# A two-layer attention and feed-forward kernel: all loops written out, and the order of work at the start of the tail changed

## The chip, the cores and the metric

The kernel runs on one core of a Trainium2 chip. A core has TensorE (PE), VectorE (DVE), ScalarE (ACT), GpSimd (POOL) and SyncE (SP, which issues the DMAs here). They run their own instruction streams in order and meet at semaphores. The metric is the time of one execution on the device, in microseconds; lower is better.

## The reference, cut to what matters

x is 2048 rows by 512, all float32. There are 16 query heads of 32 columns and one key and value head that all share.

```
h   = layernorm(x)                          # (x - mean) / sqrt(var + 1e-5), no weights
qkv = h @ w_attn.T                          # 512 + 32 + 32 columns
q, k turned by cos and sin of the position
att = softmax(q k' / sqrt(32)) v            # per head, over all 2048 keys
x1  = x + layernorm(att @ w_out.T)
z   = layernorm(x1) @ (weight * scale[:, None]).T + bias
out = x1 + layernorm(z)
```

## The kernel before, in words

Rows are handled as 16 tiles of 128. Every matrix product that needs float32 precision is made of three products of a rounded part (`_hi`) and a remainder (`_lo`); the remainder is a subtraction on DVE or POOL and the rounded part a copy on ACT.

**First stage** (`slots_a`, `span` over NQB + 1 chunks of four tiles). Per tile: statistics on DVE, norm on ACT, transposes on PE, the qkv product (24 matmuls), the turn by cos and sin on DVE (L716, L719) and POOL (L441), transposes of q and k back, their two parts taken by ACT and DVE.

**Attention** (`turn`, TURNS = 6 turns of QBUFS = 3 groups, the last with one). A group g (16 of them, 0 to 15) is four heads of one block of 512 queries. On PE the order of its work is written out in the string STEPS: 64 score matmuls (s, L922), 64 matmuls for the row maxima of the next group (u, L867), 16 sums of probabilities times v (w, L931) and 6 totals of the denominators (t, L942). DVE reduces the maxima (L676) and, in the midst of the group, takes the reciprocals of the last group's denominators in four parts (`invert`, L747). ACT does the exponentials (L609). POOL adds the probabilities of up to three key chunks (`add_chunks`, L320 and L325). At the end of a group PE transposes the negated maxima (L910), ACT and DVE take their two parts, and SP copies them into the operand of the next group (`fill_max`, L377); the first score of that group waits for this copy (L965).

**Tail** (`slots`, SLOT_CHUNKS = 5 chunks of four slots). In slot s PE does the four transposes of tile s-3 (L831), the first projection y of tile s (12 matmuls, L841, `pair_ps[.., 0:E]`) and the second projection z of tile s-3 (12 matmuls). y of tile s waits until ACT has normed y of tile s-2 (`y_normed`, L1006), since there are two rooms. Statistics are those of y (k = 1, tile s-1), of x1 (k = 2, tile s-2) and of z (k = 3, tile s-4). x1 is an addition on POOL (L498), and out another (L503). For the last group (15), DVE does four reciprocals and the product with o (`invert`, `finish`) at the start of slot 0 and the low part (`finish_lo`) at the start of slot 1, ahead of the first statistics (L794 to L799). SP reads what group 15 gave only for the copies of slots 12 to 15 (L411).

**Loops.** `span` (L246) writes out the first `first` and the last `last` passes of a body and puts those between into a hardware loop (`Fori`), where the index is a register. With its arguments: PE, ACT and DVE loop over passes 1 and 2 of the first stage, POOL over passes 1 to 3; every engine but SP loops over turns 1 to 4 of the attention (groups 3 to 14), SP over turns 1 to 3; in the tail all but SP loop over passes 1 to 3 (slots 4 to 15) and SP over 2 and 3. Groups 0, 1, 2 and 15 stand written out.

`wffn_lo` is taken by DVE ahead of slot 0 (L785 to L788), when ACT has made `wffn_hi` from the weight that POOL has scaled (L464). z of tile 0 waits for it (L1016).

Of the kernel before, what the change touches and what calls it, by code (L numbers as in the profile page):

```python
# [33 lines left out]
NQB = T // QB  # L34
# [46 lines left out]
def build(nc, x, w_qkv_t, w_out_t, w_ffn_t, ffn_scale, ffn_bias, cos, sin, eye, out):  # L81
# [3 lines left out]
    with ExitStack() as ctx:  # L85
# [159 lines left out]

        def span(eng, first, last, end, body, start=0):  # L246

            first = max(first, start)
            for i in range(start, first):
                body(i)  # L250
            if end - last > first:
                with eng.Fori(first, end - last) as i:
                    body(i)
            for i in range(max(first, end - last), end):
                body(i)
# [5 lines left out]

        LAST_SLOT = 0

# [77 lines left out]
        def _(sp):  # L341
# [18 lines left out]

            span(sp, 2, 0, NQB, reload, start=1)
            sp.dma_start(wout[:], w_out_t.rearrange("(k p) n -> p k n", p=P)).then_inc(wout_loaded, 16)
# [36 lines left out]

            span(sp, 1, 2, TURNS, turn)  # L400
            sp.dma_start(wffn[:], w_ffn_t.rearrange("(k p) n -> p k n", p=P)).then_inc(e_loaded, 16)
# [19 lines left out]

            span(sp, 2, 2, SLOT_CHUNKS + 1, slots)
            for s in stored:
# [4 lines left out]
        def _(pool):  # L428
# [18 lines left out]

            span(pool, 1, 0, NQB, slots_a)

# [36 lines left out]
            pool.wait_ge(q_turned, TILES)  # L486
            span(pool, 1, 1, TURNS, turn)

# [16 lines left out]

            span(pool, 1, 1, SLOT_CHUNKS, slots)


        @block.scalar
        def _(act):  # L510
# [47 lines left out]

            span(act, 1, 2, NQB + 1, slots_a, start=-1)
            act.wait_ge(wout_loaded, 16)  # L560
# [53 lines left out]

            span(act, 1, 1, TURNS, turn)
            act.wait_ge(scaled, KE)
# [3 lines left out]
            def slots(j):  # L620
                for u in range(4):
                    s = 4 * j + u
                    if isinstance(s, int) and s == LAST_SLOT + 1:
                        round_att(NG - 1)
# [23 lines left out]

            span(act, 1, 1, SLOT_CHUNKS, slots)


        @block.vector
        def _(dve):
# [71 lines left out]

            span(dve, 1, 2, NQB + 1, slots_a, start=-1)

# [55 lines left out]

            span(dve, 1, 1, TURNS, turn)
            dve.wait_ge(wffn_split, 1)  # L785
            dve.wait_ge(pv_done, NG * KC - TAIL)
            wait_sums(dve, NG - 1, sum_of(KC - TAIL - 1))
            split_lo(wffn_lo[:], wffn[:], wffn_hi[:], wffn_split)  # L788


            def slots(j):
                for u in range(4):
                    s = 4 * j + u
                    if isinstance(s, int) and s == LAST_SLOT:  # L794
                        for part in range(INV_PARTS):
                            invert(NG - 1, part)
                        finish(NG - 1)
                    if isinstance(s, int) and s == LAST_SLOT + 1:
                        finish_lo(NG - 1)  # L799
                    if has(s - 1):  # L800
                        dve.wait_ge(y_done, s)
                        statistics(1, (u - 1) % 4, pair_ps[:, (u - 1) % 2, 0:E], stat_e[0])
                    if has(s - 2):
                        dve.wait_ge(x1_ready, s - 1)
                        statistics(2, (u - 2) % 4, x1[:, (u - 2) % 4, :], stat_e[1])
                    if has(s - 1):
                        coefficients(1, (u - 1) % 4, std_e[0], inverse_e[0], coef_e[0], s)
                    if has(s - 2):
                        coefficients(2, (u - 2) % 4, std_e[1], inverse_e[1], coef_e[1], s - 1)
                    if has(s - 3):  # L810
                        r = (u - 3) % 2
                        dve.wait_ge(x2T_hi_ready, s - 2)
                        split_lo(x2T_lo[:, r, :], turn_ps[:, r, :], x2T_hi[:, r, :], x2T_ready)
                    if has(s - 4):
                        dve.wait_ge(z_done, s - 3)
                        wait(dve, zn_ready, s - 4)
                        nc.vector.tensor_tensor(zb[:, u % 2, :], pair_ps[:, u % 2, E:2 * E], bias_b[:],
                                                ALU.add).then_inc(z_biased, 1)
                        dve.wait_ge(z_biased, s - 3)
                        statistics(3, u, zb[:, u % 2, :], stat_e[2])  # L820
                        coefficients(3, u, std_e[2], inverse_e[2], coef_e[2], s - 3)

            span(dve, 1, 1, SLOT_CHUNKS, slots)


        @block.tensor
        def _(pe):
# [76 lines left out]

            span(pe, 1, 2, NQB + 1, slots_a, start=-1)

# [79 lines left out]

            span(pe, 1, 1, TURNS, turn)
            for c in range(KC - PV_LAG, KC):
                weighted_sum(NG - 1, c)
            for i in range(SUMS - LATE_TOTALS, SUMS):  # L990
                total(NG - 1, i)


            pe.wait_ge(wout_split, 2)

            def slots(j):
                for u in range(4):
# [6 lines left out]
                    if has(s):  # L1004
# [15 lines left out]

            span(pe, 1, 1, SLOT_CHUNKS, slots)

# [33 lines left out]
```

## Time and profile before

| | us |
|---|---|
| median of 3 runs (lowest, highest) | 1115.96 (1114.41, 1116.95) |
| the profiled execution | 1115.68 |
| its span, first to last instruction | 1113.9 |
| PE busy in the span | 1066.1 (96%) |
| DVE, POOL, ACT busy | 849.6, 831.2, 652.2 |
| mean granted TensorE clock | 0.975 |

Start times are in us from the start of the span; L12 is line 12 of the kernel. A row of the timeline gives start, duration (of all instructions merged into it), engine, line, operation, output<-inputs and how many; idle time of the engine ahead of it and what ended that follow in brackets. The chain of waits is followed back from the last instruction; its rows are start, length and what the time went to, with "issue" for time in which the engine waited for nothing that the profile shows. A row of the windows gives a stretch, its length, the busy time of PE, PE's weight loads (PEld), DVE, ACT and POOL with their counts, the granted clock of TensorE (1.00 is 2.4 GHz, 0.50 is 1.2 GHz), the share of DMA and GB/s.

### The profile page before, as it was taken

How to read it: one execution, taken by the hardware profiler on the slowest of the kernel's cores; microseconds unless marked ns; L12 is line 12 of the kernel's file. 1: busy time of each engine (PE TensorE's matmuls, PEld its weight loads, DVE VectorE, ACT ScalarE, POOL GpSimd, SP SyncE). 2: the span in 40 equal slices, each digit the busy share in tenths (PEclk: the TensorE clock that was granted, in tenths of full speed). 3: DMA queues.
4: the chain of work that ended last, by engine and by line, in shares of the span. 5: the costliest groups of instructions: out<-in, count | busy, mean ns of one | idle time of the engine just before them, and what ended most of it. 6: DMA issues, size and time to landing. Idle time of an engine off the chain costs nothing.

```text
span 1113.9 us, 19768 instructions
## 1 busy us (share of the span) xinstructions
PE 1066.1 (96%) x5856; PEld 580.5 (52%) x5856; DVE 849.6 (76%) x1484; ACT 652.2 (59%) x1257; POOL 831.2 (75%) x261
## 2 busy tenths in 40 slices
PE   5999899999999999999999999999999999997995
PEld 5994444444454545454545454544454444336884
DVE  6989877878787878687878687877787787346885
ACT  5540356666666656466657565756575666745654
POOL 1431298989798989698989698989698989762443
PEclk9995699999999999999999999999999999998999
DMA  4140101010101010101010101010101000143531
GB/s 149 57 123 1 29 1 30 1 29 1 30 1 30 1 30 2 32 1 30 1 30 2 33 1 30 1 30 2 32 1 31 1 2 1 39 131 116 189 113 56
DMA packets 36512, 39.60 MB, mean 36 GB/s; under 512 B 5040, under 2 KB 22064, under 8 KB 36400
## 3 DMA queue, kind: packets, MB, share of 16 engines
q1 hardware_dynamic: 36400, 38.23, 12.0%
q8 instruction: 56, 0.92, 0.3%
q14 instruction: 56, 0.46, 0.1%
HBM read 12.78 MB, written 4.19 MB: 15 GB/s over the span
## 4 chain that ended last, share of the span: by engine, by line
PE 85%; DVE 5%; issue 5%; POOL 2%; ACT 1%; DMA 1%; SPq 0%; POOLq 0%; DVEq 0%; ACTq 0%
PE work_ps L922 23%; PE work_ps L867 23%; PE o_ps L931 21%; PE work_ps L841 9%; PE den_ps L942 7%; DVE max_part L676 4%; PE work_ps L831 1%; ACT probs L603 1%; POOL o_t L503 1%; PE o_ps L831 1%; DMA q_op<-neg_t 1%; POOL wffn L464 1%; DMA x_in<-x 1%; POOL chunk_sum L320 0%; DVE rden L747 0%
## 5 line engine op out<-in xcount | busy, mean ns | idle before, releaser
L676 DVE TENSOR_REDUCE max_part<-work_ps 128x1 f32<-128x512 f32 (+1 forms) x992 | 627.0, 698 | 131.4 <-PE work_ps L867 122.3
L609 ACT ACTIVATE probs<-work_ps 128x512 f32<-128x512 f32 x960 | 494.7, 616 | 294.0 <-PE work_ps L922 291.7
L320 POOL TENSOR_TENSOR chunk_sum<-probs 128x2048 f32<-128x2048 f32 x93 | 425.9, 4579 | 137.6 <-ACT probs L609 127.4
L922 PE MATMUL work_ps<-q_op,k_op 98*128 98x512 f32 x1024 | 383.8, 415 | 5.5 <-DMA q_op<-neg_t 2.8
L867 PE MATMUL work_ps<-k_op,q_op 96*128 96x512 f32 x960 | 376.7, 421 | 4.5 <-issue 4.2
L325 POOL TENSOR_TENSOR chunk_sum<-chunk_sum,probs 128x2048 f32<-128x2048 f32 x62 | 284.4, 4587 | 9.1 <-ACT probs L609 5.4
L867 PEld LDWEIGHTS work_ps<-k_op,q_op 96*128 96x128 f32 x960 | 178.7, 190 | 161.5 <-DVE max_part L676 95.8
L931 PE MATMUL o_ps<-probs,v_sb 128*32 128x512 f32 x2048 | 254.0, 602 | 2.0 <-issue 2.0
L922 PEld LDWEIGHTS work_ps<-q_op,k_op 98*128 98x128 f32 x1024 | 191.6, 190 | 123.2 <-ACT probs L609 54.3
L931 PEld LDWEIGHTS o_ps<-probs,v_sb 128*32 128x32 f32 x2048 | 52.4, 109 | 118.5 <-issue 75.3
L942 PE MATMUL den_ps<-chunk_sum,ones 128*32 128x512 f32 x768 | 102.4, 594 | 0.0
L747 DVE RECIPROCAL rden<-den_ps 128x128 f32<-128x128 f32 x64 | 56.0, 920 | 10.3 <-PE den_ps L942 10.3
L441 POOL TENSOR_TENSOR q_rot<-rot_a,rot_b 128x512 f32<-128x512 f32 x16 | 20.7, 1295 | 55.2 <-DVE rot_b L719 55.2
L841 PE MATMUL work_ps<-wout_hi,att_t 128*128 128x512 f32 x128 | 45.2, 416 | 7.0 <-ACT yn L525 7.0
L942 PEld LDWEIGHTS den_ps<-chunk_sum,ones 128*32 128x32 f32 x768 | 23.9, 110 | 52.5 <-issue 51.9
L498 POOL TENSOR_TENSOR x<-xe_in,yn 128x512 f32<-128x512 f32 x16 | 20.7, 1292 | 39.7 <-ACT yn L525 39.7
L503 POOL TENSOR_TENSOR o_t<-x,zn 128x512 f32<-128x512 f32 x16 | 20.5, 1279 | 34.0 <-ACT zn L525 34.0
L740 DVE TENSOR_TENSOR neg_t<-work_ps,neg_t 16x128 fp32r<-16x128 f32 x16 | 4.5, 279 | 51.1 <-ACT neg_t L569 51.1
L520 ACT ACTIVATE sd<-mv,eps 128x1 f32<-128x1 f32 x64 | 18.8, 293 | 36.5 <-DVE mv L662 35.8
L841 PE MATMUL work_ps<-wqkv_hi,xT_hi 128*128 128x288 f32 x128 | 39.7, 310 | 0.3 <-DVE wqkv_lo L657 0.3
L603 ACT ACTIVATE probs<-work_ps 128x1024 f32<-128x1024 f32 x32 | 30.2, 1034 | 14.1 <-PE work_ps L922 13.9
L841 PE MATMUL work_ps<-wqkv_lo,xT_hi 128*128 128x288 f32 x128 | 38.2, 298 | 0.0
(75 smaller groups left out, 765.0 us busy)
## 6 DMA issues: line engine op xcount, KB each, us to landing
q_op<-q_hi SPq DMA_DIRECT2D x128, 64.0 KB, 2.0
x_in<-x SPq DMA_DIRECT2D x16, 256.0 KB, 2.6
q_op<-q_lo SPq DMA_DIRECT2D x64, 64.0 KB, 2.0
att_t<-q_hi SPq DMA_DIRECT2D x16, 256.0 KB, 3.3
att_t<-q_lo SPq DMA_DIRECT2D x16, 256.0 KB, 3.4
xe_in<-x SPq DMA_DIRECT2D x16, 256.0 KB, 2.9
out<-o_t SPq DMA_DIRECT2D x16, 256.0 KB, 2.3
wqkv<-w_qkv_t SPq DMA_DIRECT2D x4, 288.0 KB, 4.2
```

What stands on the lines that cost most here:

```text
L320: first = on.tensor_tensor(at, probs[:, ring[0], :], probs[:, ring[1], :], ALU.add)
L325: on.tensor_tensor(at, at, probs[:, ring[2], :], ALU.add).then_inc(whole, 1)
L503: nc.gpsimd.tensor_tensor(o_t[:, u, :], x1[:, u, :], zn[:, u % 2, :], ALU.add).then_inc(o_ready, 1)
L603: nc.scalar.activation(probs[:, c % PRING, h * QB:(h + 2) * QB], last_room((HG * c + h) // 2), ACT.Exp, scale=SCALE).then_inc(exp_done, 2)
L609: nc.scalar.activation(probs[:, c % PRING, h * QB:(h + 1) * QB], score_room(b, HG * c + h), ACT.Exp, scale=SCALE).then_inc(exp_done, 1)
L676: nc.vector.tensor_reduce(max_part[:, h * UT + u, keys:keys + 1], wide_room(k) if is_group(g, 0) else unit_room(k), AX.X, ALU.max).then_in ...
L747: nc.vector.reciprocal(rden[:, cols], den_ps[:, cols]).then_inc(den_inv, 1)
L841: last = nc.tensor.matmul(dst, lhs(a, k), rhs(b, k), start=(k == 0 and n == 0), stop=(k == KE - 1 and n == 2))
L867: mm = nc.tensor.matmul(unit_room(k), q_tile, k_op[0:QROWS, keys * QB:(keys + 1) * QB], start=True, stop=True)
L922: nc.tensor.matmul(dst, k_op[:, c * P:(c + 1) * P], q_op[:, b, h, :], start=True, stop=True).then_inc(qk_done, 1)
L931: last = nc.tensor.matmul(o_ps[h * D:(h + 1) * D, :], v_sb[:, c, :], probs[:, c % PRING, h * QB:(h + 1) * QB], start=(c == 0), stop=(c == ...
L942: last = nc.tensor.matmul(den_ps[h * D:(h + 1) * D, :], ones[:], chunk_sum[:, i % 2, h * QB:(h + 1) * QB], start=(i == 0), stop=(i == SUMS ...
```

## The change

All loops are written out: `span` loses its arguments for them and only calls the body for each pass. At the start of the tail five things move:

- PE: the last two totals (16 matmuls) of group 15 go from ahead of slot 0 to behind y of slot 0.
- DVE: the four reciprocals of group 15 go from slot 0 to the ends of slots 2 to 5 (INVERT_SLOT = 2), one in each; the product goes to the start of slot 6, the low part to the start of slot 8.
- ACT: the rounded part of group 15 goes from slot 1 to slot 7; a square root of one element per row (of `eps`, into a place not yet in use) is added ahead of `wffn_hi`.
- `wffn_lo` goes from DVE to POOL, ahead of POOL's slots.

```diff
-        def span(eng, first, last, end, body, start=0):
-            first = max(first, start)
-            for i in range(start, first):
-                body(i)
-            if end - last > first:
-                with eng.Fori(first, end - last) as i:
-                    body(i)
-            for i in range(max(first, end - last), end):
+        def span(end, body, start=0):
+            for i in range(start, end):
                 body(i)
...
-        LAST_SLOT = 0
+        INVERT_SLOT = 2
+        FINISH_SLOT = INVERT_SLOT + INV_PARTS
...  POOL
-            span(pool, 1, 1, TURNS, turn)
+            span(TURNS, turn)
+
+            pool.wait_ge(wffn_split, 1)
+            pool.wait_ge(pv_done, NG * KC - TAIL)
+            wait_sums(pool, NG - 1, sum_of(KC - TAIL - 1))
+            nc.gpsimd.tensor_tensor(wffn_lo[:], wffn[:], wffn_hi[:].bitcast(F32), ALU.subtract).then_inc(wffn_split, 1)
...  ACT
+            nc.scalar.activation(sd[:, 0, 0:1], eps[:], ACT.Sqrt)
             act.wait_ge(scaled, KE)
             split_hi(wffn_hi[:], wffn[:], wffn_split)
...
-                    if isinstance(s, int) and s == LAST_SLOT + 1:
+                    if s == FINISH_SLOT + 1:
                         round_att(NG - 1)
...  DVE
-            dve.wait_ge(wffn_split, 1)
-            dve.wait_ge(pv_done, NG * KC - TAIL)
-            wait_sums(dve, NG - 1, sum_of(KC - TAIL - 1))
-            split_lo(wffn_lo[:], wffn[:], wffn_hi[:], wffn_split)
...
-                    if isinstance(s, int) and s == LAST_SLOT:
-                        for part in range(INV_PARTS):
-                            invert(NG - 1, part)
+                    if s == FINISH_SLOT:
                         finish(NG - 1)
-                    if isinstance(s, int) and s == LAST_SLOT + 1:
+                    if s == FINISH_SLOT + 2:
                         finish_lo(NG - 1)
...
+                    if 0 <= s - INVERT_SLOT < INV_PARTS:
+                        invert(NG - 1, s - INVERT_SLOT)
...  PE
             for c in range(KC - PV_LAG, KC):
                 weighted_sum(NG - 1, c)
-            for i in range(SUMS - LATE_TOTALS, SUMS):
-                total(NG - 1, i)
...
                         last.then_inc(y_done, 1)
+                    if s == 0:
+                        for i in range(SUMS - LATE_TOTALS, SUMS):
+                            total(NG - 1, i)
```

## Rows read from the trace of the kernel before

**Rows 1.** The page: shares of the chain of waits.

```profile
PE 85%; DVE 5%; issue 5%; POOL 2%; ACT 1%; DMA 1%; SPq 0%; POOLq 0%; DVEq 0%; ACTq 0%
```

**Rows 2.** Windows from transpose to transpose of line 910: groups 1, 3, 6, 12, 14.

```profile
176.55:230.83 54.28, 54.28 (x306) 26.51 (x305) 43.00 (x70) 34.06 (x68) 47.47 (x12) 1.00 0.06 16
...
285.10:340.04 54.94, 54.20 (x306) 26.50 (x305) 43.05 (x70) 34.03 (x68) 47.81 (x13) 1.00 0.06 16
...
448.31:506.41 58.10, 55.33 (x306) 26.73 (x305) 43.03 (x70) 34.05 (x68) 48.14 (x13) 1.00 0.07 16
...
779.95:837.08 57.13, 55.30 (x307) 26.75 (x306) 43.03 (x70) 34.04 (x68) 48.14 (x13) 1.00 0.07 16
...
891.20:945.28 54.08, 54.08 (x307) 26.51 (x305) 42.97 (x70) 34.01 (x68) 48.20 (x13) 1.00 0.01 2
```

**Rows 3.** The chain of waits behind the loop's first branch back.

```profile
448.58 1.60 issue
```

**Rows 4.** The chain of waits at the start of group 3.

```profile
286.88 2.71 DMA q_op<-neg_t
```

**Rows 5.** Timeline of PE from the last totals to the first second projection.

```profile
994.05 1.90 PE L942 MATMUL den_ps<-chunk_sum,ones 128*32 128x512 f32 x16
...
1008.78 0.77 PE L841 MATMUL work_ps<-wout_hi,att_t 128*128 128x512 f32 x1 [7.04 <-ACT yn L525]
...
1017.02 0.51 PE L841 MATMUL work_ps<-wffn_hi,x2T_hi 128*128 128x512 f32 x1 [0.18 <-DVE x2T_lo L657]
```

**Rows 6.** Timeline of POOL at 88.29; SP, ACT and DVE around 1000; DMA landing.

```profile
88.29 4.53 POOL L484 TENSOR_TENSOR wout_lo<-wout,wout_hi 128x2048 fp32r<-128x2048 f32 x1 [4.05 <-ACT wout_hi L515]
...
990.02 0.67 SPq L414 DMA_DIRECT2D att_t<-q_lo  x1
...
996.52 1.92 ACT L515 ACTIVATE wffn_hi<-wffn 128x2048 fp32r<-128x2048 f32 x1 [4.74 <-POOL wffn L464]
...
998.34 0.58 ACT L575 ACTIVATE o_sb<-o_ps 128x512 f32<-128x512 f32 x1
998.47 2.29 DVE L657 TENSOR_TENSOR wffn_lo<-wffn,wffn_hi 128x2048 fp32r<-128x2048 f32 x1 [4.36 <-ACT wffn_hi L515]
...
1000.68 3.38 DVE L747 RECIPROCAL rden<-den_ps 128x128 f32<-128x128 f32 x4
...
1006.09 0.69 DVE L660 BATCH_NORM_STATS2 st<-work_ps 128x6 f32<-128x512 f32 x1
...
att_t<-q_lo SPq DMA_DIRECT2D x16, 256.0 KB, 3.4
```

**Rows 7.** The chain of waits and DVE's timeline in a steady slot.

```profile
1037.99 0.44 PE work_ps L831 x4
1038.43 5.55 PE work_ps L841 x24
...
1039.09 0.69 DVE L657 TENSOR_TENSOR x2T_lo<-work_ps,x2T_hi 128x512 fp32r<-128x512 f32 x1 [0.47 <-ACT x2T_hi L633]
```

**Rows 8.** Timeline of DVE: product with cos, three tiles.

```profile
26.25 0.76 DVE L716 TENSOR_TENSOR rot_a<-work_ps,cos_sb 128x576 f32<-128x576 f32 x1
...
30.58 0.76 DVE L716 TENSOR_TENSOR rot_a<-work_ps,cos_sb 128x576 f32<-128x576 f32 x1
...
34.94 0.76 DVE L716 TENSOR_TENSOR rot_a<-work_ps,cos_sb 128x576 f32<-128x576 f32 x1
```

**Rows 9.** The chain of waits at y of tile 2, and a window in it.

```profile
1008.78 4.84 PE work_ps L841 x12
...
1010.00:1012.50 2.50, 2.50 (x7) 1.93 (x7) 1.51 (x6) 1.49 (x3) 0.34 (x1) 0.50 0.60 160
```

**Rows 10.** Timeline: POOL beside DVE's addition; the page's group of POOL's additions.

```profile
961.92 3.17 DVE L320 TENSOR_TENSOR chunk_sum<-probs 128x2048 f32<-128x2048 f32 x1 [1.35 <-ACT probs L603]
962.90 3.35 POOL L453 TENSOR_TENSOR o_sb<-o_sb,rden 128x512 f32<-128x512 f32 x1
...
L498 POOL TENSOR_TENSOR x<-xe_in,yn 128x512 f32<-128x512 f32 x16 | 20.7, 1292 | 39.7 <-ACT yn L525 39.7
```

More of the change, by code:

```diff
@@ L359, in reload @@
                     load_x(4 * j + u, u)
-            span(sp, 2, 0, NQB, reload, start=1)
+            span(NQB, reload, start=1)
             sp.dma_start(wout[:], w_out_t.rearrange("(k p) n -> p k n", p=P)).then_inc(wout_loaded, 16)
@@ L398, in turn @@
                         fill_max(g + 1, (b + 1) % QBUFS)
-            span(sp, 1, 2, TURNS, turn)
+            span(TURNS, turn)
             sp.dma_start(wffn[:], w_ffn_t.rearrange("(k p) n -> p k n", p=P)).then_inc(e_loaded, 16)
@@ L420, in slots @@
                         sp.dma_start(out_t[:, bass.ds(s - 8, 1), :], o_t[:, u, :]).then_inc(stored[u], 16)
-            span(sp, 2, 2, SLOT_CHUNKS + 1, slots)
+            span(SLOT_CHUNKS + 1, slots)
             for s in stored:
@@ L446, in slots_a @@
                                             ALU.add).then_inc(rotated, 1)
-            span(pool, 1, 0, NQB, slots_a)
+            span(NQB, slots_a)
             def finish(g):
@@ L486, in _ @@
             pool.wait_ge(q_turned, TILES)
-            span(pool, 1, 1, TURNS, turn)
+            span(TURNS, turn)
+            pool.wait_ge(wffn_split, 1)
+            pool.wait_ge(pv_done, NG * KC - TAIL)
+            wait_sums(pool, NG - 1, sum_of(KC - TAIL - 1))
+            nc.gpsimd.tensor_tensor(wffn_lo[:], wffn[:], wffn_hi[:].bitcast(F32), ALU.subtract).then_inc(wffn_split, 1)
             def slots(j):
@@ L504, in slots @@
                                                 ALU.add).then_inc(o_ready, 1)
-            span(pool, 1, 1, SLOT_CHUNKS, slots)
+            span(SLOT_CHUNKS, slots)
         @block.scalar
@@ L557, in slots_a @@
                                              ACT.Copy).then_inc(v_taken, 1)
-            span(act, 1, 2, NQB + 1, slots_a, start=-1)
+            span(NQB + 1, slots_a, start=-1)
             act.wait_ge(wout_loaded, 16)
@@ L613, in turn @@
                         take_max(g + 1)
-            span(act, 1, 1, TURNS, turn)
+            span(TURNS, turn)
+            nc.scalar.activation(sd[:, 0, 0:1], eps[:], ACT.Sqrt)
             act.wait_ge(scaled, KE)
@@ L647, in slots @@
                         normed_to(zn[:, u % 2, :], zb[:, u % 2, :], 3, u, zn_ready)
-            span(act, 1, 1, SLOT_CHUNKS, slots)
+            span(SLOT_CHUNKS, slots)
         @block.vector
@@ L724, in slots_a @@
                             reduce_unit(0, k)
-            span(dve, 1, 2, NQB + 1, slots_a, start=-1)
+            span(NQB + 1, slots_a, start=-1)
             def negate(g):
@@ L782, in turn @@
                         take_lo(g + 1)
-            span(dve, 1, 1, TURNS, turn)
-            dve.wait_ge(wffn_split, 1)
-            dve.wait_ge(pv_done, NG * KC - TAIL)
-            wait_sums(dve, NG - 1, sum_of(KC - TAIL - 1))
-            split_lo(wffn_lo[:], wffn[:], wffn_hi[:], wffn_split)
+            span(TURNS, turn)
             def slots(j):
@@ L821, in slots @@
                         coefficients(3, u, std_e[2], inverse_e[2], coef_e[2], s - 3)
-            span(dve, 1, 1, SLOT_CHUNKS, slots)
+                    if 0 <= s - INVERT_SLOT < INV_PARTS:
+                        invert(NG - 1, s - INVERT_SLOT)
+            span(SLOT_CHUNKS, slots)
         @block.tensor
@@ L903, in slots_a @@
                             max_unit(0, 0, k, 1)
-            span(pe, 1, 2, NQB + 1, slots_a, start=-1)
+            span(NQB + 1, slots_a, start=-1)
             def turn_max(g):
@@ L985, in turn @@
                         turn_max(g + 1)
-            span(pe, 1, 1, TURNS, turn)
+            span(TURNS, turn)
             for c in range(KC - PV_LAG, KC):
                 weighted_sum(NG - 1, c)
-            for i in range(SUMS - LATE_TOTALS, SUMS):
-                total(NG - 1, i)
             pe.wait_ge(wout_split, 2)
@@ L1019, in slots @@
                         last.then_inc(z_done, 1)
-            span(pe, 1, 1, SLOT_CHUNKS, slots)
+            span(SLOT_CHUNKS, slots)
 def kernel(**inputs):
```

## The prediction, made before the changed kernel was run

> **What bounds the kernel now.** I read the page first. The chain that ended last is TensorE for 85% of the span, and 5% is "issue", time in which an engine waited for nothing on record [rows 1]. So only two things can bring much here: TensorE time that is idle, and the order of the last stage. I therefore cut the span at the transposes of line 910, one at the end of each group of four heads, and took the busy times of each group [rows 2]. The reader is to see three kinds of group: those inside a pass of the loop (eight, 54.08 to 54.15 us, mean 54.12; the last of them stands there) keep TensorE busy throughout; groups 1 and 2, which stand written out ahead of the loop, last 54.28 and 54.27 (group 1 stands there), busy throughout too; and the groups behind a branch back last 58.10 (6) and 57.13 (12; 9 is like it, 57.05). The chain of waits names the excess: an issue piece of 1.60 us behind the first branch, with a shorter one in the weighted sums after it, and the like behind the other two [rows 3]. The copies by DMA end ahead of their use nearly everywhere.
>
> Then the tail, in the timeline. After the attention TensorE computes the first output projections of tiles 0 and 1 by 1001.74 and sits idle 7.04 us until ACT has normed tile 0's [rows 5]. VectorE is why: it does the wffn_lo subtraction, four reciprocals, the last group's product and its low part, and only at 1006.09 the first statistics [rows 6]. The first second projection starts at 1017.02, and from then on a slot lasts 5.99 us (0.44 transposes + 5.55 for 24 matmuls), with no gap [rows 5, 7].
>
> **The change part by part.** The sum is made against the profiled execution, 1115.68 us (span 1113.9); the median of the runs is 1115.96, 0.28 more, which I add at the end.
>
> *Attention loops written out.* Groups 3 to 14 run in the loop now, from the transpose at 285.10 to that at 945.28: 660.18 us. Written out they are code like groups 1 and 2, so I price them at the mean of those, 54.275: 12 x 54.275 = 651.3, **8.9 us less**. The same by parts: three branches back cost 58.10 + 57.05 + 57.13 - 3 x 54.12 = 9.9; the loop's entry (group 3, 54.94) costs 0.8 over 54.12; and straight code gives back 12 x 0.155 = 1.9. What the 0.155 is I can't see in the rows; it may be how ACT and VectorE fall against each other and not the code. Bounds: 54.12 a group gives 10.8 less. If each entry of a turn of three groups behaves like group 3, where the copies of the negated maxima landed after 2.71 us and TensorE waited 0.73 for them [rows 4], groups 3, 6, 9 and 12 last 54.94 - 54.28 = 0.66 more each, 2.6 in all, and this part gives 6.3.
>
> The Trainium skill ("Runtime: NRT & Kernel Launch", Instruction fetch mechanics) says that straight code is fetched ahead in blocks and that crossing a block is mostly hidden, while a taken branch to code outside the window stalls. By it a written-out group costs what a looped one does and this part gives 10.8; groups 1 and 2 are 0.155 above that, so the trace agrees with the branch and not quite with "hidden", and the row decides the sum.
>
> *Loops of the first stage written out.* From about 35 us VectorE is the bound there: its product with cos starts 4.33 us apart in written-out code (26.25, 30.58) and 4.36 apart once the loop is entered (34.94, and so on to 65.46) [rows 8]. Eight looped tiles x 0.03 = **0.2 us less**; between 0 and 0.5.
>
> *Loops of the tail written out.* TensorE's slots are 5.99 us in and out of the loop, without a stall at its branches. I take 0, since VectorE waits 0.47 for ACT in each slot anyway [rows 7]; no more than that 0.47 per branch, twice, could come or go.
>
> *The new order of the tail*, step by step. TensorE's last weighted sums end at about 994.1. The 16 total matmuls (1.9 us [rows 5]) go behind y0, so y0 may start 1.8 earlier; its operand is there (second copy issued at 990.02, 3.4 us to landing: 993.4 [rows 6]). y0 takes 12 x 0.231 = 2.8 and ends at 997.1, totals 998.7, y1 1001.6, and y2 follows if tile 0 is normed.
> VectorE ends its last chunk sum at 994.1 and is free: statistics of y0 997.15 to 998.1. ACT has still wffn_hi (waits for GpSimd's scaling, ends 998.44) and the copy of o (998.92) in front [rows 6], so the root runs 998.95 to 999.25, coefficients to 999.7, y0 normed at 1000.5, 8.1 earlier than now. y2 goes without a gap, 1001.7 to 1004.5. The early root hides its table load (1.28) in ACT's wait ahead of 996.5; it was hidden before as well, behind it the first mv came at 1007.04, so 0.
> GpSimd takes the wffn_lo subtraction: 4.53 for the same shape at 88.29 [rows 6] against 2.29 on VectorE, from 998.50 to 1003.0. Queued behind it on GpSimd is x1 of tile 0, 1003.05 to 1004.3, and for that wait VectorE (statistics of x1), ACT and TensorE's transposes. VectorE: 1004.35 to 1005.3; coefficients of tiles 1 and 0 to 1006.1, with them ACT norms y1 (1006.5) and x1 (1007.2). TensorE: idle 1004.5 to 1007.25, transposes to 1007.7, y3 to 1010.5. Meanwhile VectorE does reciprocal 1 (1006.1 to 1007.0), statistics of tiles 2 and 1 (to 1008.9), x2T_lo 1009.85 to 1010.55. z0 starts at 1010.6 instead of 1017.02: **6.4 less**. Part of it is the clock: y2 took 4.84 us at 1008.78, since the granted clock was 0.50 there (1.2 GHz) behind the 7.04 us of idle [rows 9]. I take the new 2.8 us of idle not to bring that, because in group 6, with 58.10 - 55.33 = 2.8 us idle close behind the branch, the clock stayed 1.00, 2.4 GHz [rows 2]; if it does, 4.84 - 2.8 = 2.0 are lost.
> The price: VectorE gets a reciprocal (0.85) in slots 3, 4, 5, the product (0.69) in 6, the low part (0.69) in 8, and ACT a copy (0.63) in 7. A slot holds 0.47 of idle before x2T_lo, and x2T_lo ends 1.4 before TensorE wants it (transposes at 1037.99, + 0.44 + 2.78 = 1041.2, against 1039.8 [rows 7]). Slot 4 ends 1.3 early, slot 5 0.9, slot 6 0.25 late, slot 7 0.5 early, slot 8 just in time: **0.3 more**. Without that cover all of 3 x 0.85 + 2 x 0.69 = 3.9 would be paid. SP waits for the last group's two parts before the copies of slot 12 only, four slots behind the low part: 0.
> Tail **6.1 less**; bounds: 6.4 - 3.9 = 2.5 less with nothing of it covered, 8.1 less if x1 is not held by GpSimd.
>
> Sum: -8.9 - 0.2 - 6.1 = -15.2. 1115.68 - 15.2 = 1100.5, with 0.28 for the median **1100.8 us**.
>
> **The rivals.**
> *A, the copies of the maxima come late in every group.* Group 3, the first in the loop, waited 0.73 us for them; written out, every group has new code. 12 x 0.66 = 7.9 back: 1108.7 [rows 2, 4]. For it: the first score starts right as they land, with no margin. Against: groups 1 and 2 have new code too and wait nothing.
> *B, GpSimd holds the tail.* Beside VectorE's two-input sum (3.17 us) its multiplication of 128x512 took 3.35 us; additions of that shape take 1.29 [rows 10]. Were wffn_lo held by 2.1 in that way, the gap would be 4.9 us and the clock would fall too (2.0, above): 4.1 back, 1104.9. Against: VectorE's work from 998.5 to 1003 is statistics of a PSUM tile and small coefficients. The Trainium skill ("SBUF — State Buffer", SBUF: two separate sides) gives this as an exclusive lock that a VectorE operation takes only with two SBUF inputs or in a two-port mode; the trace agrees for the two-input sums, and by the rule nothing holds wffn_lo, as in the forecast.
> *C, slower.* One mechanism: written-out code starves TensorE. Each branch back shows what it costs when the next code isn't there: 57.13 - 54.12 = 3.0 [rows 2]. If each of 12 written-out groups paid it once, 12 x 3.0 = 36: 1137. It turns the result from 15.2 / 12 = 1.3 us a group on. For it: there is more code, and every engine then runs all of it once from memory. Against: groups 1 and 2 are written out on all engines and TensorE was busy for the whole of both.
>
> **How the numbers follow.** Forecast 0.70, own range 1098 to 1103.5; A 0.10; B 0.13; C 0.05; the rest (0.02) no change. The range takes the low bounds (10.8, 0.5 and 8.1 less: 1096.6), B, and the stretch toward A: 1096.5 to 1107. 0.2% (2.2 us) is what a measurement can tell here. Faster 0.93, same 0.02, slower 0.05.
>
> **What would show it.** Transposes of line 910 at equal distances of 54.1 to 54.3, no issue piece of over 0.5 us on TensorE between groups; a first score that waits for its copy in more than one group is A. In the tail the first statistics within 3 us of the end of the attention, wffn_lo on GpSimd at about 4.5, TensorE idle under 3 us ahead of the first transposes and at full clock behind it (else B), slots of 5.99 with at most one late one. The forecast is wrong if groups 3 to 14 average over 54.6, or z0 starts less than 5 us earlier behind the last weighted sum.

## The result, and the profile after

The changed kernel takes 1106.13 us (median of 4 runs, 1105.38 to 1108.82) against 1116.42 for the kernel before on the same chip: ratio 0.9915, 95% interval 0.9894 to 0.9937. That is faster by 10.3 us, where 15.2 were forecast (1100.8); the time lies inside the range of 1096.5 to 1107, near its upper end, and outside the 1098 to 1103.5 to which the forecast itself had given a chance of 0.70. The profiled execution took 1105.38 us, its span is 1103.4 (before 1113.9), the granted clock 0.977 on average.

The span split at the same marks in both traces (the transpose of the negated maxima, line 906 now, and the first second projection, z0):

| stretch | before | after | difference | forecast |
|---|---|---|---|---|
| start to the opening of group 3 | 285.10 | 283.89 | -1.21 | -0.2 |
| groups 3 to 14 | 660.18 | 654.56 | -5.62 | -8.9 |
| group 15's transpose to z0 | 71.74 | 67.68 | -4.06 | -6.4 |
| z0 to the end | 96.86 | 97.27 | +0.41 | +0.3 |

The shares of the chain of waits by engine answer to [rows 1]; 3 points more for POOL, and the copies by DMA now have 2%:

```profile
PE 80%; issue 5%; DVE 5%; POOL 5%; ACT 2%; DMA 2%; SPq 0%; DVEq 0%; POOLq 0%; ACTq 0%
```

The windows from transpose to transpose, of groups 3, 5, 10 and 14, answer to [rows 2] (columns as there):

```profile
283.89:338.46 54.57, 54.28 (x306) 26.55 (x305) 43.01 (x70) 34.16 (x68) 48.53 (x13) 1.00 0.06 15
...
392.76:448.53 55.77, 54.47 (x307) 26.53 (x305) 43.10 (x70) 34.05 (x68) 48.12 (x13) 1.00 0.06 16
...
665.56:721.43 55.87, 54.47 (x307) 26.55 (x306) 43.10 (x70) 34.07 (x68) 48.17 (x13) 1.00 0.06 15
...
884.16:938.45 54.29, 54.27 (x307) 26.53 (x305) 43.02 (x70) 34.10 (x68) 48.29 (x13) 1.00 0.00 1
```

The branches are gone, and the groups are 54.2 to 54.3 us long as forecast (group 3 takes 54.57), but two of them, 5 and 10, last 1.5 us more, with PE idle for 1.30 and 1.39. The chain of waits says what for; its three longest copies of the maxima, at the opening of groups 5, 10 and 15, answer to [rows 4]:

```profile
394.54 3.36 DMA q_op<-neg_t
...
667.34 3.46 DMA q_op<-neg_t
...
940.26 2.78 DMA q_op<-neg_t
```

In the thirteen other groups the first of the two copies of the maxima lands after 1.8 us and the second after 1.87, and behind the first group none of them holds PE. (Group 15's holds it for 0.73 to 0.75 us even when it is on time, before the change too; here for 1.65.) What differs stands in the DMA queues of the 3 us around the copy of group 5 (queue and kind: packets, MB, share of 16 engines):

```profile
q1 hardware_dynamic: 128, 0.11, 15.8%
q8 instruction: 1, 0.02, 2.3%
```

One packet of 16 KB of code. The page has 46 of this kind (0.75 MB), and TensorE's compiled stream is 11914 instructions of 64 bytes, which fill 46.5 such packets of 256: q8 carries TensorE's own code. A group is 616 instructions, 2.41 blocks, so the place of the copy in the block repeats nearly every fifth group. That became the theory to test. The trace of the kernel before has the same thing, and the prediction passed it by: the second copies of groups 3, 6, 9 and 12, at the entry and the branches back of the loop, land after 2.71, 3.65, 2.57 and 2.64 us, and a packet of q8 starts beside each (287.46, 451.29, 616.83, 782.07; other engines' code comes near them too), while those of the other groups take 1.87 or 1.88.

The tail on PE answers to [rows 5], and GpSimd's part to [rows 6]:

```profile
1001.33 1.11 PE L827 MATMUL work_ps<-ident,xl 128*128 128x128 f32 x4 [3.63 <-ACT xl L525]
1002.09 0.77 PE L837 MATMUL work_ps<-wout_hi,att_t 128*128 128x512 f32 x1
...
1006.13 0.40 PE L837 MATMUL work_ps<-wffn_hi,x2T_hi 128*128 128x512 f32 x1
```

The 7.04 us of idle ahead of y2 are gone; 3.63 us stand ahead of tile 0's transposes, and behind these the clock fell: 0.54 over 1001.0 to 1004.0, and y3 takes 1006.13 - 1002.09 = 4.0 us where full speed makes 2.8. From z0 on the slots are 5.99 us, one of them late: z of tile 3 waited 0.22 for x2T_lo at 1024.50 and its slot took 0.48 more.

### The profile page after: what moved, and what is told of

Same layout as the page of the kernel before. It is cut to its first block, busy times and chain, and to the rows that moved or that the text cites. A ratio compares the mean times of both kernels' runs of the same rounds, so it can differ in the third digit from the quotient of the medians.

```text
span 1103.4 us, 16080 instructions
## 1 busy us (share of the span) xinstructions
PE 1062.5 (96%) x5856; PEld 579.5 (53%) x5856; DVE 847.8 (77%) x1483; ACT 652.0 (59%) x1258; POOL 836.6 (76%) x262
## 4 chain that ended last, share of the span: by engine, by line
PE 80%; issue 5%; DVE 5%; POOL 5%; ACT 2%; DMA 2%; SPq 0%; DVEq 0%; POOLq 0%; ACTq 0%
PE work_ps L918 23%; PE work_ps L863 23%; PE o_ps L927 20%; PE den_ps L938 7%; PE work_ps L837 5%; DVE max_part L677 4%; POOL o_t L503 1%; POOL x L498 1%; DMA q_op<-neg_t 1%; PE o_ps L827 1%; PE work_ps L827 1%; POOL chunk_sum L315 1%; POOL wffn L459 1%; DMA x_in<-x 0%; ACT probs L603 0%
## 5 line engine op out<-in xcount | busy, mean ns | idle before, releaser
L918 PE MATMUL work_ps<-q_op,k_op 98*128 98x512 f32 x1024 | 387.8, 418 | 8.7 <-DMA q_op<-neg_t 5.7
L927 PE MATMUL o_ps<-probs,v_sb 128*32 128x512 f32 x2048 | 249.3, 599 | 0.0
```

The costliest lines, as they stand in the source:

```text
L918: nc.tensor.matmul(dst, k_op[:, c * P:(c + 1) * P], q_op[:, b, h, :], start=True, stop=True).then_inc(qk_done, 1)
L927: last = nc.tensor.matmul(o_ps[h * D:(h + 1) * D, :], v_sb[:, c, :], probs[:, c % PRING, h * QB:(h + 1) * QB], start=(c == 0), stop=(c == ...
```

## The experiments

Eleven kernels. Most are the changed kernel with one more edit. The medians of the kernel before are 1115.71 to 1116.42 by series (the ratios are each taken within one series), the timed runs of one kernel spread by 0.8 to 6 us, and there is one trace of each kernel. So a difference of about 1 us is read from the traces, by "z0 at", the distance from group 15's transpose to z0.

| | kernel | median us | ratio to before [95%] | z0 at |
|---|---|---|---|---|
| | before | 1116.42 | 1 | 71.74 |
| | changed | 1106.13 | 0.9915 [0.9894, 0.9937] | 67.68 |
| 1 | loops only | 1112.30 | 0.9978 [0.9964, 0.9992] | 73.06 |
| 2 | tail only | 1112.01 | 0.9967 [0.9955, 0.9979] | 66.81 |
| 3 | 25 more instructions on TensorE | 1100.87 | 0.9869 [0.9852, 0.9887] | 66.51 |
| 4 | 51 more | 1105.25 | 0.9906 [0.9893, 0.9919] | 66.80 |
| 5 | 3 + wffn_lo on VectorE, first | 1100.97 | 0.9864 [0.9847, 0.9880] | 66.06 |
| 6 | 3 + wffn_lo behind x1 | 1100.03 | 0.9864 [0.9848, 0.9881] | 64.82 |
| 7 | 3 + wffn_lo on VectorE, slot 1 | 1100.09 | 0.9854 [0.9838, 0.9871] | 63.85 |
| 8 | 3 + matmuls in the gap | 1100.83 | 0.9863 [0.9847, 0.9880] | 65.26 |
| 9 | 3 + reciprocals first | 1106.34 | 0.9907 [0.9892, 0.9922] | 71.24 |
| 10 | 6 + wffn_hi behind yn | 1098.96 | 0.9840 [0.9827, 0.9854] | 64.16 |
| 11 | 3 - early root | 1101.24 | 0.9863 [0.9848, 0.9879] | 65.26 |

**1 and 2: each half of the change alone.** In kernel 1 `span` of the kernel before writes its loops out; in kernel 2 the changed kernel gets the loops of before back for the first stage and the attention.

```diff
-            if end - last > first:
-                with eng.Fori(first, end - last) as i:
-                    body(i)
-            for i in range(max(first, end - last), end):
+            for i in range(start, end):
                 body(i)
```

> All loops written out, the order of the tail as before. Theory: the loops are worth what the changed kernel shows up to the start of group 15: about -1.2 us in the first stage and -5.6 in groups 3 to 14, so 6.8 us off the kernel before, with group 15's copy of the maxima late as well (+0.9) about 1110.5 us against 1116.4. The copies behind the transposes that open the counting of groups 5, 10 and 15 take 3.3 us or more, the others about 2; ordinary groups 54.2 to 54.3 us. Rival 1 (the prediction's own sizes: every group 54.28 and no late copy): -9.1, 1107.3 us. Rival 2 (written-out code costs what the branches gave back, and the changed kernel's gain is the tail's): 1115 to 1117 us.

> The new tail, written out, behind the loops of before (those of the first stage and of the attention stay). Theory: from the last group's transpose to the start of z0 about 4 to 5 us less than before's 71.74, no late copy of group 15's maxima unless its code boundary falls there; 0.4 given back in the slots; so -4 to -5 us, 1111.4 to 1112.4 against 1116.4. Rival (the prediction's size of the tail): -6.1, 1110.3. If e1 and e2 do not add up to the change's -10.3 within 1 us, one part changes what the other costs.

The loops alone gave 3.4 us by the medians (ratio 0.9978), less than the theory's 5.9. The late copies are those expected, at groups 5, 10 and 15 (3.10, 3.66 and 2.50 us), the ordinary groups 54.25 to 54.36 us. Groups 3 to 14 took 656.04 us, 4.1 less than before, because group 10 lasted 57.42 and not 55.9: PE's wait of 1.60 us for the copy was followed by a fall of the clock, as the window from that group's transpose shows (length, PE busy, granted clock, DMA share, GB/s), and the old tail behind a late copy took 1.3 more (0.7 passed on from the copy; the gap ahead of y2 grew to 8.73 us, and y2 behind it took 0.6 longer at the low clock):

```profile
665.32:675.00 9.68, 8.08 (x41) 0.84 0.26 64
```

The tail alone gave 3.7 by the medians; z0 comes 71.74 - 66.81 = 4.93 earlier, with no late copy of group 15. The sum of both is 7.1 against the change's 10.3, a difference of more than the 1 us that the expectation had named as the sign of parts that change each other's cost. In the traces 2.8 are missing, and 2.3 of them lie in groups 3 to 14: the fallen clock in group 10 of kernel 1 (1.5), and in kernel 2 0.8 more than before, in a group behind a branch where the clock fell too (group 9, 57.83 us against 57.05). So most of it is a clock that fell in some executions and not in others. Whether the halves also act on each other by a few tenths these runs can't tell. Rival 2 of 1 fell: written-out code does gain.

**3 and 4: TensorE's code shifted in its blocks.** Nothing of the work changes.

```diff
+            for _ in range(50):      # 102 for the second; two waits make one instruction
+                pe.wait_ge(const_set, 3)
             pe.wait_ge(ident_loaded, 16)
```

> The changed kernel with 25 more instructions at the start of TensorE's stream (waits that are long satisfied), so that every later instruction stands 25 places further on in its 256-instruction block of code. Counted from the start of the program the max transposes of groups 5, 10 and 15 stand at places 123, 131 and 139 of their block, and no other one between 84 and 170; with 25 more none stands between 109 and 147. Theory (a block of TensorE's code that is fetched while the copy of the maxima runs makes that copy late): no late copy in any group, groups 5 and 10 are 54.2 to 54.3 us long, group 15's copy lands after about 2, and the run is 1.5 + 1.6 + 0.9 = 4.0 us faster than the changed kernel: 1102.1 us. Rival (the late copies have a cause in the work itself, such as a turn of a buffer or the copy's own queue): groups 5, 10 and 15 stay late, 1106 us.

> As e3 with 51 more instructions instead of 25. The max transposes at places 118, 126 and 134 of their block are now those of groups 2, 7 and 12; 5, 10 and 15 stand at 174, 182 and 190. Theory: groups 7 and 12 take about 55.8 us (group 2 lies in the first stage and shows it less), groups 5, 10 and 15 54.2 to 54.3, so the late copies move by two groups; the run is about 0.9 us faster than the changed kernel: 1105.2 us. Rival (late copies belong to groups 5, 10 and 15 whatever the code's place): they stay there, 1106 us.

With 25 more the late copies are gone. Groups 4 to 14 last 54.23 to 54.38 us, group 15's copy lands after 1.87, and the windows of groups 5 and 10 are as long as their neighbours':

```profile
393.45:447.69 54.24, 54.22 (x306) 26.53 (x305) 43.01 (x70) 34.07 (x68) 48.21 (x13) 1.00 0.07 16
664.80:719.07 54.27, 54.25 (x306) 26.54 (x305) 43.01 (x70) 34.08 (x68) 48.22 (x13) 1.00 0.06 16
```

From 395 to 398 us, the stretch shown above for the changed kernel, its DMA queues have no packet of code (the packet came at 393.99, ahead of the issue of the second copy at 395.23):

```profile
q1 hardware_dynamic: 139, 0.14, 18.9%
```

With 51 more they moved to groups 7 and 12, as counted beforehand; the chain of waits:

```profile
502.83 3.17 DMA q_op<-neg_t
...
775.56 3.42 DMA q_op<-neg_t
...
941.27 1.87 DMA q_op<-neg_t
```

Group 2 was expected late as well, less visibly, as it was taken to lie in the first stage. It opens at 229.4 us, in the attention, and was not late: 1.88 us, with the packet of code 1.1 us behind the landing.

Group 7 lasted 55.57 us; group 12 57.17, with the clock at 0.88 over its first 14.2 us behind a wait of 1.37. So a late copy costs 1.2 to 1.6 us, and 2.9 to 3.2 where the clock falls with it; the changed kernel's two waits of 1.30 and 1.39 had no fall behind them, so the length of the wait alone does not decide it. By place in the block, the copy took 3.36 and 3.10 at 123, 3.17 at 126, 3.46 and 3.66 at 131, 3.42 at 134, 2.78 and 2.50 at 139, and was not late at 118 or below, nor at 148 or above. By the medians kernel 3 is 5.3 us faster than the changed kernel (4.0 expected). In the profiled executions it is 3.6: 3.2 in groups 3 to 14, 1.2 in the tail, and 0.8 given back in the first stage. Kernel 4 is 0.9 faster by the medians, as expected, but part of that is luck: its groups 3 to 14 took 655.79 us in the trace against 654.56, since the clock fell in group 12. The rival, a cause in the work itself, is out: the work is the same. I count this as shown.

The packets in the traces say a little more. A copy on time ends in 16 packets of 4 bytes that start within 0.15 us (group 6 of the changed kernel: 451.58 to 451.73). Of the second copies of groups 5 and 10, and of 7 and 12 in kernel 4, fifteen of these are on time (group 5: 395.81 to 395.95) and the sixteenth comes only when the packet of code is over (395.73 to 396.83). So it looks as if one of 16 parts is held and not the whole copy. That the part shares a DMA engine with the packet of code is an argument and was not tested.

All further kernels build on 3, whose attention is undisturbed.

**5 to 7: where wffn_lo is made.** 5 puts it back ahead of VectorE's slots; 6 leaves it on GpSimd, behind x1 of tile 0; 7 has it on VectorE at the end of slot 1. The diff of 6:

```diff
...
-            nc.gpsimd.tensor_tensor(wffn_lo[:], wffn[:], wffn_hi[:].bitcast(F32), ALU.subtract)...
             def slots(j):
...
                         nc.gpsimd.tensor_tensor(x1[:, r, :], xe_in[:, r, :], yn[:, (u - 1) % 2, :],
                                                 ALU.add).then_inc(x1_ready, 1)
+                    if s == 1:
...  the waits of before
+                        nc.gpsimd.tensor_tensor(wffn_lo[:], wffn[:], wffn_hi[:].bitcast(F32), ALU.subtract)...
```

> As e3, with one part of the tail's change undone: the low half of the FFN's weight is made on VectorE ahead of the slots and not on GpSimd. Against e3 (1100.9 us; its z0 starts at 1002.61, 66.5 us behind group 15's transpose): VectorE can begin it only when wffn_hi is there (989.3 in e3) and stands still until then, so the first projection's statistics start at about 991.6 instead of 986.44. Theory: x1 of tile 0 starts 2 to 2.7 us later than in e3 (about 996), z0 and the end with it, 1103 us; the TensorE gap ahead of the first turn of a tile (3.65 us in e3) grows, and the clock falls at least as long. Rival (what the prediction's rival B says: GpSimd is what holds the tail, so the freed GpSimd gives a gain): z0 earlier than e3's, 1099 us.

> As e3, with wffn_lo on GpSimd behind x1 of tile 0 instead of ahead of it. In e3 that x1 is ready to start at 991.2 (the end of yn) and starts at 993.93 behind wffn_lo. Theory (wffn_lo ahead of x1 sets the first turn, and the 3.65 us gap of TensorE ahead of it brings the 1.2 GHz level for the next 3 us): the turn starts 2.7 us earlier, the gap is about 1 us, the full clock stays, y3 takes 2.8 instead of 3.8 us; z0 3.7 us earlier, unless x1 of tile 1, now behind wffn_lo, comes late (+0.5): 1097.2 to 1097.9 us. Rival (the fall of the clock has nothing to do with the gap): z0 2.7 us earlier, the half clock behind the turn as in e3, 1098.2 us. Rival (x2T_lo, the statistics or wffn_lo's end set z0): less than 1 us gained, 1100 us.

> As e3, with wffn_lo on VectorE at the end of slot 1, behind the coefficients of tile 0 and the statistics of tile 1. Theory: x1 of tile 0 starts at 991.2 as in e6, but its statistics wait for wffn_lo on VectorE (2.3 us from 992.2), until 994.5 instead of e6's 992.5; so z0 about 1.5 us later than in e6 and 2.2 us earlier than in e3: 1098.7 us. Rival (VectorE and GpSimd together are slower at it, 4 us and more, as they share the port): z0 no earlier than e3's, 1101 us.

In kernel 3 x1 starts when GpSimd ends wffn_lo, though its input was there at 991.2:

```profile
989.38 4.61 POOL L487 TENSOR_TENSOR wffn_lo<-wffn,wffn_hi 128x2048 fp32r<-128x2048 f32 x1 [2.02 <-ACT wffn_hi L515]
993.93 1.28 POOL L498 TENSOR_TENSOR x<-xe_in,yn 128x512 f32<-128x512 f32 x1
```

5 missed its expectation: z0 came not 2 to 2.7 us later but 0.45 earlier. VectorE alone does wffn_lo in 2.29 us where GpSimd takes 4.61; tile 0's turn (its transposes on PE) came 0.5 later. TensorE's pause moved ahead of y2, and the low clock with it (0.59 over 993.4 to 997.4), so that y2 was slow and y3 ran at full clock:

```profile
993.42 0.76 PE L837 MATMUL work_ps<-wout_hi,att_t 128*128 128x512 f32 x1 [2.98 <-ACT yn L521]
```

So moving wffn_lo to GpSimd was worth nothing in this change.

In 6 the turn comes 1.5 us earlier, not 2.7, and z0 1.7, not 3.2 to 3.7. The turn waits for the statistics of y1, which stand ahead of x1's on VectorE, and y1 itself was late by an accident of this execution: in group 15 the clock fell, and the last weighted sums ended 48.92 us behind the transpose (47.3 in kernels 2 to 5). The window 40 to 44 us behind the transpose (length, PE busy, granted clock, DMA share, GB/s; kernel 3 has 1.00 there):

```profile
975.60:979.60 4.00, 4.00 (x22) 0.57 0.00 0
```

The kernel before has the same fall in its trace (48.95), the others have not. Behind the turn the full clock stays, and 0.90 us are lost ahead of z0, since x1 of tile 1 now waits for wffn_lo on GpSimd. This wait, and not the turn, holds z0. 7 was expected 1.5 us behind 6 and gives the earliest z0 of all, 0.97 ahead of 6 and 2.66 ahead of 3: x1 of tile 1 no longer stands behind wffn_lo. That is so although GpSimd's x1 takes 2.52 us instead of 1.29 beside VectorE's subtraction:

```profile
991.88 2.52 POOL L494 TENSOR_TENSOR x<-xe_in,yn 128x512 f32<-128x512 f32 x1 [3.95 <-ACT yn L521]
```

By the medians the three can't be told from 3. The expected medians of 5 (1103 us) and 6 (1097.2 to 1097.9) were missed with the traces' times.

**8: the gap filled.** Nothing but 13 matmuls, whose results nobody reads.

```diff
+                        if t == 0:
+                            pe.wait_ge(o_taken, NG)
+                            for _ in range(13):
+                                nc.tensor.matmul(o_ps[:], wout_hi[:, 0, 0:P], wout_hi[:, 0, :], ...)
                         pe.wait_ge(xl2_ready, t + 1)
```

> As e3, with 13 more matmuls of 128x512 on constants into the output bank of attention, which nobody reads any more, in TensorE's gap ahead of the first turn of a tile (3.65 us in e3; 13 take about 3.0). Theory (the gap brings the 1.2 GHz level for 3 us, which stretches the first turn and y3): the turn starts when it did, the full clock stays, z0 comes 1.2 to 1.4 us earlier: 1099.6 us. Rival (z0 waits for something else than TensorE's own rate, or the clock falls anyway): within 0.3 us of e3, 1100.9 us.

Tile 0's turn starts at 998.10 (998.06 in kernel 3), and z0 1.25 us earlier: the theory's 1.2 to 1.4. The window 997.5 to 1002.5 (columns as above), kernel 3 and then kernel 8:

```profile
997.50:1002.50 5.00, 4.44 (x16) 0.67 0.85 251
```

```profile
997.50:1002.50 5.00, 4.84 (x23) 1.00 0.79 245
```

So the 3.65 us of idle do bring the 1.2 GHz level here, and it costs 1.25 us. The medians (1100.83 and 1100.87) don't resolve it.

**9: the reciprocals first again**, on VectorE, with the product and its low part, ahead of the first statistics; ACT's rounding in slot 1.

```diff
-                    if s == FINISH_SLOT:
+                    if s == 0:
+                        for part in range(INV_PARTS):
+                            invert(NG - 1, part)
                         finish(NG - 1)
-                    if s == FINISH_SLOT + 2:
+                    if s == 1:
                         finish_lo(NG - 1)
...
-                    if 0 <= s - INVERT_SLOT < INV_PARTS:
-                        invert(NG - 1, s - INVERT_SLOT)
```

> As e3, with the part undone that gives the tail its new beginning: the four reciprocals of the last heads, the product and its low part stand on VectorE ahead of the first projection's statistics again (ACT's rounding one slot earlier too); wffn_lo stays on GpSimd and the totals behind y0. In e3 z0 starts 66.5 us behind group 15's transpose. Theory: the reciprocals start when the totals end (53.2 behind the transpose), 4 x 0.9 + 0.7 for them and the product, then the statistics of y0 at about 57.6 instead of 50.3; VectorE now holds x1 of tile 0 and not GpSimd, from 57.8 to about 61.3, so the first turn of a tile comes 3.5 us later and z0 2.5 to 3.5 later (y2 falls into the gap and y3 is at full clock or not); the slots behind it gain 0.2: 1103.2 to 1104.2 us against 1100.9, with TensorE idle over 5 us ahead of y2. Rival (the order on VectorE is worth nothing, GpSimd holds the tail anyway, and the tail's gain lies in the totals behind y0 or in the loops): within 1 us of e3.

1106.34 us, 5.5 more than kernel 3: the theory in kind, and 2 us beyond its size. VectorE's timeline:

```profile
988.57 3.39 DVE L748 RECIPROCAL rden<-den_ps 128x128 f32<-128x128 f32 x4 [4.60 <-PE den_ps L940]
992.00 2.72 DVE L753 TENSOR_TENSOR o_sb<-o_sb,rden 128x512 f32<-128x512 f32 x1
...
996.02 0.69 DVE L661 BATCH_NORM_STATS2 st<-work_ps 128x6 f32<-128x512 f32 x1
```

The product takes 2.72 us here and 0.69 elsewhere: it runs beside GpSimd's wffn_lo, both with two inputs in SBUF, and is held until that ends (994.17). I had priced it at 0.7. The gap ahead of y2 is 7.20 us (7.04 before the change), and the clock falls behind it (0.64 over 992 to 1000). z0 at 71.24 against 66.51: 4.7 us, nearly all of the tail's 5.2. But 2.0 of the 4.7 are the held product, which the kernel before doesn't have, as its wffn_lo is not on GpSimd. So 4.7 is the price of the old order beside the new place of wffn_lo; what it is without that, no run shows.

**10: the chain from y0 shortened.** On 6, ACT norms y0 before it makes wffn_hi and copies o.

```diff
-            act.wait_ge(scaled, KE)
-            split_hi(wffn_hi[:], wffn[:], wffn_split)
-            take(NG - 1)
+            act.wait_ge(scaled, 1)
...
                         normed_to(yn[:, r, :], pair_ps[:, r, 0:E], 1, (u - 1) % 4, y_normed)
+                    if s == 1:
+                        act.wait_ge(scaled, KE)
+                        split_hi(wffn_hi[:], wffn[:], wffn_split)
+                        take(NG - 1)
```

> As e6 (wffn_lo on GpSimd behind x1 of tile 0), and on ACT wffn_hi and the copy of o behind the norming of y0 instead of ahead of it. In e6 z0 starts 64.8 us behind group 15's transpose, with 1.8 us of TensorE idle; y0's statistics wait on VectorE until ACT has done wffn_hi and o_sb. Theory (those two hold the chain that ends in the turn of tile 0 and in x1 of tile 1): y0 normed about 1.5 us earlier; x1 of tile 1 1.1 earlier; z0 at 63.3, 1.5 us earlier than e6 and 3.2 earlier than e3: 1097.7 to 1098.5 us. Rival (TensorE's own order, y1 behind the totals and its statistics ahead of x1's on VectorE, holds the turn): the turn as in e6, z0 only 0 to 0.9 earlier, 1099 us or more.

The median is 1098.96, the lowest of all and 17.5 us below the kernel before in the same series; but z0 comes only 0.66 us earlier than in 6. As the rival said, tile 0's turn waits for y1's statistics:

```profile
992.26 0.70 DVE L664 BATCH_NORM_STATS2 st<-work_ps 128x6 f32<-128x512 f32 x1 [3.06 <-PE work_ps L840]
...
997.78 0.69 DVE L664 BATCH_NORM_STATS2 st<-x 128x6 f32<-128x512 f32 x1 [1.28 <-POOL x L494]
```

x1 of tile 0 was ready at 991.4 and its statistics start at 993.13. Part of that is a late copy again: y0 waited 0.85 us for att_t, whose second copy landed after 4.99 us (3.29 in kernel 3) with a packet of code beside it, and y1 ended later by as much. The turn does not set z0, though. The second row shows what does: the statistics of tile 1's x1, the addition that stands behind wffn_lo on GpSimd, which ended 0.66 earlier than in 6. Kernel 7 has that out of the way; 7 and 10 together were not tried.

**11: without the early root.** The one line `nc.scalar.activation(sd[:, 0, 0:1], eps[:], ACT.Sqrt)` is left out.

> As e3, without the root of the constant that loads ACT's table of roots ahead of the wait for wffn. Theory: the load (1.28 us) then stands ahead of the first deviation and delays y0's norming by about 1.3 us, 991.2 to 992.5, while x1 of tile 0 waits for wffn_lo on GpSimd until 993.9 anyway: no change, 1100.9 us, z0 66.5 behind group 15's transpose. Rival (the early load is part of the gain): z0 1.3 us later, 1102.2 us.

Tile 0's turn is where it was, 61.97 us behind the transpose, for the reason expected. But z0 is 1.25 us earlier: the table load (1.28 us at 989.34) delays y2, TensorE's idle splits into 1.54 and 2.21, and the clock stays at 1.00 over 997.5 to 1002.5. The early root gained nothing, and on this path it made one long pause of two short ones. The median (1101.24) doesn't show it.

## Why the prediction was right, and where not

Right within its range, but 5.3 us too low, and outside its own 0.70 band. Three of its signs came out against the forecast: a first score waited for its copy in two groups (the sign of A), the clock was low behind the gap (the sign of B), and z0 came 3.3 us earlier behind the last weighted sum and not 5 or more, which the prediction had named as the forecast being wrong. (Late sums shorten that distance, and they were late in both traces: by 1.6 us before, where the clock fell in group 15, and by 0.9 in the changed kernel, behind the late copy. Measured from the transpose the gain is 4.06, under 5 as well.) The average of groups 3 to 14, 54.55 us, kept just under its limit of 54.6. The range held because it had been stretched toward A and B, and each came true in part. The misses can be put on single steps. Kernel 3, the changed kernel without late copies, is the fair test of the sum:

| step | forecast | changed kernel | kernel 3 |
|---|---|---|---|
| first stage | -0.2 | -1.21 | -0.37 |
| attention loops | -8.9 | -5.62 | -8.81 |
| tail to z0 | -6.4 | -4.06 | -5.23 |
| slots | +0.3 | +0.41 | +0.33 |
| span | -15.2 | -10.5 | -14.1 |

*Attention loops.* The term was 12 x 54.275 = 651.3 us; kernel 3 took 651.37. The loop's entry and branches cost what [rows 2] showed; for the written-out groups as a whole the price of 54.275 held. What failed in the changed kernel is the assumption that groups 1 and 2 stand for all: they are two of the five places in the block that a group can have, and the late one first came at group 5. Rival A named the right wait, the copy of the maxima, and the right row [rows 4], with the wrong reach (every group, for new code) and too small a price (0.66 for 1.5). A count of TensorE's instructions per group, with the late copies at the loop's entry and branches in the trace before, would have told which.

The Trainium skill ("Runtime: NRT & Kernel Launch", Instruction fetch mechanics) calls the crossing of a block mostly hidden. For TensorE's own stream these runs agree: no issue piece stands between the groups. What they add is that the fetch can delay a small copy by 1.5 us.

*Written-out groups 0.155 longer than looped ones.* That held (54.2 to 54.3 against 54.12). It isn't in any DMA or wait; ACT's exponentials average 609 ns over the run against 616 before, which goes the other way. It stays open.

*First stage.* The first load of x heads the chain, and its duration scatters (5.69 us before, 5.17 in the changed kernel, 6.12 in kernel 3, 7.01 in kernel 7). The opening of group 3 less this load is at 279.4 before and at 279.2 in kernel 2, the two with loops. In the eleven written-out kernels it is at 278.1 to 279.3 (kernels 9 and 10 at 279.1 and 279.3), 278.5 in the mean. So the step may be worth some 0.8 us, above the bound of 0.5, but with a scatter of 1.2 it isn't resolved, and its cause stays open. Of the changed kernel's 1.21, 0.52 is the load.

*Tail.* The order of events came as worked out: y0, its statistics at 3.1 us behind y0's start, wffn_lo on GpSimd (4.61 us against my 4.53), x1 right behind it, the transposes right behind ACT's norming. The turn stands 61.96 us behind the transpose in kernel 3; the forecast's 1007.25 is 61.97. Mis-sized was one assumption, that the clock stays at 2.4 GHz behind the gap. The price is 1.25 us (8 and 11), the whole difference between 6.4 and kernel 3's 5.2. The gap was 3.63 to 3.66 in the changed kernel, 3 and 4, not 2.8, since TensorE came to y2 1.1 us earlier than worked out from the trace before, with its fallen clock in group 15. A gap of 2.8 would hardly have saved the term: in kernel 5 one of 2.98 brought the low clock too. The evidence for it was misread: the 2.8 us of idle in group 6 [rows 2] are two waits, 1.60 at 448.58 and 1.17 at 452.75, with work between, and kernel 11, with its two of 1.54 and 2.21, shows that such a pair can leave the clock alone. The late copy of group 15 took 1.2 more in the changed kernel (its z0 at 67.68 against 66.51), 0.9 of it the copy itself. Rival B had the clock's fall and put it on a lock between GpSimd and VectorE; wffn_lo was not held. The lock did show in 7 and 9, where VectorE reads two inputs from SBUF at the time.

*What I credited wrongly.* I priced the tail as one chain and never asked what each edit gives. The reciprocals' move gives up to 4.7 (9, with what is said there); wffn_lo's, which I treated as part of the gain, gives nothing (5), and the early root nothing (11).

## What to carry to other kernels

When a loop is written out, count the instructions of one pass against the block of code that a packet carries (here 256): a small copy on the critical path that meets such a packet is late, in every pass where the two fall together, and a few idle instructions at the start move it. After a pause of an engine is shortened, look for what the next wait in the same chain is (here GpSimd, then VectorE's order of statistics), before a further move is priced. Two short pauses of TensorE can be cheaper than one long one, so don't add up idle time across them when a clock is to be forecast.

## What the runs showed of the hardware

- A 16 KB packet of TensorE's code beside a copy of 32 packets (8 KB) stretches issue to landing from 1.87 us to 2.5 to 3.7; in the copies looked at, one of the copy's 16 closing packets was late and fifteen were not.
- At the opening of a group, waits of TensorE of 1.37 (kernel 4), 1.60 (kernel 1) and 1.74 us (kernel 2) were followed by the 1.2 GHz level (granted clock 0.88 over 14.2 and 0.84 over 9.7 us in the first two). Waits of 1.06 to 1.39 in the changed kernel, 1 and 4, and of 1.26 to 1.61 before and in kernel 2, were not, nor was one of 1.65 at group 15 in the changed kernel. In the tail pauses of 2.98, 3.65 and 7.04 us were, a pair of 1.54 and 2.21 was not. In group 15 the clock fell in two of thirteen traces without a wait of over 0.3 us near. So the length of the wait alone does not decide; what does is open.
- GpSimd's 128x512 addition takes 1.29 us, beside a VectorE subtraction in SBUF 2.52; VectorE's 128x512 product takes 0.69, beside a GpSimd subtraction 2.72.
